# Cross-attention and recurrent layer, fp32: the order of v_w, the first value tile and the queries, and the place of a table load

**Trace summary.** The page is one execution under the profiler, slowest core; times in us unless marked ns, Lnnn a source line. Parts: engine busy times, 40 slices in busy tenths (PEclk is TensorE's granted clock), DMA queues, the critical chain, the costliest instruction groups (busy, mean ns, idle before and its releaser), DMA issues.

```text
span 159.4 us, 2759 instructions; the slowest of 8 cores (156.7 to 159.4 us)
## 1 busy us (share of the span) xinstructions
PE 148.4 (93%) x1047; PEld 119.4 (75%) x1047; DVE 99.8 (63%) x247; ACT 74.2 (47%) x190; POOL 34.5 (22%) x56
## 2 busy tenths in 40 slices
PE   7999958999997899999999899999989999999992
PEld 5389956668775768989896779999928645888981
DVE  0693295378696416586667567265999995536813
ACT  3240430078379306897776579044400580208710
POOL 1000060000082000000000100770499679200000
PEclk9999995699999879999999999999999999999999
DMA  5999999999896104999999940000000000000001
GB/s 118 237 300 337 328 358 329 337 288 207 258 298 251 76 4 139 305 317 327 319 325 337 372 183 2 4 0 2 0 2 4 0 0 0 0 4 0 0 0 51
DMA packets 4887, 25.57 MB, mean 160 GB/s; under 512 B 660, under 2 KB 989, under 8 KB 2442
## 3 DMA queue, kind: packets, MB, share of 16 engines
q1 hardware_dynamic: 4870, 25.40, 49.5%
q10 hardware_dynamic: 4, 0.00, 0.0%
HBM read 25.20 MB, written 0.20 MB: 159 GB/s over the span
## 4 chain that ended last, share of the span: by engine, by line
PE 76%; DVE 9%; ACT 7%; POOL 4%; issue 2%; DVEq 0%; ACTq 0%; POOLq 0%
PE PS L604 9%; PE PS L547 9%; PE PS L387 7%; PE PS L367 7%; PE PS L369 6%; PE PS L368 6%; POOL arena L1290 3%; PE PS L374 3%; PE PS L655 3%; PE PS L453 3%; PE PS L744 3%; PE PS L664 2%; ACT L772 2%; PE PS L641 2%; PE PS L587 2%; PE PS L490 2%
## 5 line engine op out<-in xcount | busy, mean ns | idle before, releaser
L547 PEld LDWEIGHTS PS<-arena 128*128 128x128 f32 x128 | 16.3, 191 | 1.7 <-issue 0.4
L1290 POOL TENSOR_TENSOR arena<-arena 128x400 f32<-128x400 f32 x15 | 15.3, 1041 | 10.1 <-ACT arena L924 7.3
L547 PE MATMUL PS<-arena 128*128 128x100 f32 x128 | 16.2, 273 | 0.3 <-DVE arena L1070 0.3
L794 ACT ACTIVATE arena<-arena 100x461 f32<-100x461 f32 x16 | 10.7, 674 | 12.0 <-DVE arena L1008 12.0
L604 PE MATMUL PS<-arena 128*128 128x100 f32 x128 | 15.9, 275 | 0.3 <-POOL arena L1277 0.3
L604 PEld LDWEIGHTS PS<-arena 128*128 128x128 f32 x128 | 15.5, 192 | 0.7 <-issue 0.6
L1165 DVE TENSOR_TENSOR_SCAN arena<-PS,arena 128x400 f32<-128x400 f32 x16 | 15.6, 978 | 0.0
L374 PE MATMUL PS<-arena 128*128 128x128 f32 x84 | 12.2, 293 | 1.0 <-POOL arena L1236 1.0
L374 PEld LDWEIGHTS PS<-arena 128*128 128x128 f32 x84 | 11.3, 205 | 2.0 <-POOL arena L1236 1.0
L1083 DVE TENSOR_TENSOR down_w_lo<-arena,down_w_hi 128x512 fp32r<-128x512 f32 x16 | 11.0, 687 | 0.5 <-ACT down_w_hi L849 0.4
L1159 DVE TENSOR_TENSOR arena<-PS,arena 128x396 f32<-128x396 f32 x16 | 8.8, 552 | 2.3 <-ACT arena L919 1.8
(11 more groups left out here) (191 smaller groups left out, 317.3 us busy)
## 6 DMA issues: line engine op xcount, KB each, us to landing
arena<-in_up_w SPq DMA_DIRECT2D x4, 1024.0 KB, 21.1
arena<-in_down_w SPq DMA_DIRECT2D x4, 1024.0 KB, 25.6
arena<-in_hk SPq DMA_DIRECT2D x4, 488.0 KB, 7.5
arena<-in_mix_w SPq DMA_DIRECT2D x1, 1280.0 KB, 8.8
arena<-in_q_w SPq DMA_DIRECT2D x2, 512.0 KB, 10.5
arena<-in_v_w SPq DMA_DIRECT2D x1, 1024.0 KB, 13.2
arena<-in_out_w SPq DMA_DIRECT2D x1, 1024.0 KB, 13.9
arena<-in_Wv SPq DMA_DIRECT2D x1, 1024.0 KB, 11.7
```

The costliest lines, as they stand in the source:

```text
L547: mm = pe.matmul(PS[:, UP_BANKS + j % 4, 0:T], up_w[:, j // UP_TILES, k, (j % UP_TILES) * P:(j % UP_TILES + 1) * P], normed[:, k, :], star ...
L794: act.activation(probs[g][0:T, j, :], S[0:T, hd % 4, :], ACT.Exp, scale=-1.0, bias=neg_max[0:T, hd:hd + 1], accum_out=row_sum[0:T, hd:hd + ...
L1290: pool.tensor_tensor(Z[:, t, :, :], Z[:, t, :, :], r32, ALU.mult).then_inc(p_pool, 1)
```

**Starting point.**

| what | value |
|---|---|
| time, median of 3 (lowest to highest) | 162.88 us (162.32 to 163.17) |
| the profiled execution's own time, and its span | 161.16 us, 159.4 us (core 6) |
| spans of the 8 cores | 156.7 to 159.4 us |
| granted TensorE clock, mean of each core | 0.968 (core 6) to 0.989 |
| granted clock from 24.6 to 30.3 us, by core | 0.72, 0.70, 0.70, 1.00, 0.70, 0.70, 0.50, 0.70 |
| granted clock from 56 to 62 us, by core | 1.00, 0.93, 1.00, 0.90, 1.00, 1.00, 0.83, 1.00 |
| PE, DVE, ACT, POOL busy, share of the span | 93%, 63%, 47%, 22% |
| share of PE in the chain that ended last | 76% |

**Reference program.**

```python
h = jnp.concatenate([x, latents], axis=1)                  # 361 + 100 rows
q = (latents @ q_w + q_b).reshape(b, k_len, NH, DH)
kv = (h @ kv_w + kv_b).reshape(b, p + k_len, NH, DH, 2)    # keys and values
kmat, v = (kv[..., 0], kv[..., 1])
attn = jnp.einsum('bkhd,bnhd->bhkn', q, kmat) / DH
attn = jnp.where(full_mask[:, None, None, :], attn, -jnp.inf)
attn = softmax(attn)
attn_out = jnp.einsum('bhkn,bnhd->bkhd', attn, v).reshape(b, k_len, H)
attn_out = attn_out @ out_w + out_b + residual
out = rmsnorm(attn_out, postnorm_w)
out = gelu(out @ mlp_w1 + mlp_b1) @ mlp_w2 + mlp_b2
...
```

**Change tried.** The load of v_w is issued ahead of q_w. ScalarE makes all four hi parts of v_w behind those of h, and VectorE all four lo parts, ahead of the rests of the keys; GpSimd takes none. TensorE computes the first value tile between the keys and the queries. The queries go to banks 5, 6, 7 and again 5, and the fourth waits until VectorE has taken the first; the second value tile waits for all four. VectorE stores the first value tile ahead of the splits of q. The load of the square root's table stands behind the last copy of attention.

```diff
-        K_BANKS, Q_BANKS, SCORE_BANKS, V_BANKS = 0, 4, 0, (4, 5, 4, 5)
+        K_BANKS, Q_BANKS, SCORE_BANKS, V_BANKS = 0, (5, 6, 7), 0, (4, 5, 4, 5)
...
@@ SyncE
             sp.dma_start(consts[:, 0:EARLY], d["vec"]).then_inc(c_in, 16)
+            sp.dma_start(flat(v_w_in), d["v_w"]).then_inc(v_in, 16)
             for half in range(2):
                 sp.dma_start(q_w[:, 2 * half:2 * half + 2, :, :].rearrange("p m k c -> p (m k c)"),
                              d["q_w"][half * P:(half + 1) * P, :]).then_inc(q_in[half], 16)
-            sp.dma_start(flat(v_w_in), d["v_w"]).then_inc(v_in, 16)
...
@@ TensorE
             def values(kt):
-                if kt < 2:
-                    pe.wait_ge(q_split, kt + 1)
+                if kt == 0:
+                    pe.wait_ge(v_bias_done, 1)
+                elif kt == 1:
+                    pe.wait_ge(q_split, KT)
                 else:
                     pe.wait_ge(v_out, kt - 1)
                 for k in range(KT):
                     if kt == 0:
-                        pe.wait_ge(vw_lo_dve if k % 2 else vw_lo_pool, k // 2 + 1)
+                        pe.wait_ge(vw_lo, k + 1)
...
+            def queries():
+
+                for m in range(KT):
+                    if m == 0:
+                        pe.wait_ge(mask_done, 1)
+                    if m >= len(Q_BANKS):
+                        pe.wait_ge(q_split, m - len(Q_BANKS) + 1)
+                    if m % 2 == 0:
+                        pe.wait_ge(q_in[m // 2], 16)
+                    for k in range(KT):
+                        mm = pe.matmul(PS[:, Q_BANKS[m % len(Q_BANKS)], 0:T], q_w[:, m, k, :], latents[:, k, :],
+                                       start=(k == 0), stop=(k == KT - 1))
+                    mm.then_inc(q_full_s, 1)
...
             values(0)
+            queries()
             scores(0)
             values(1)
...
@@ ScalarE
+            act.wait_ge(v_in, 16)
+            for k in range(KT):
+                act.copy(v_w[0][:, k, :], v_w_in[:, k, :]).then_inc(vw_hi, 1)
             act.wait_ge(c_in, 16)
...
             exps(3, (2, 3))
-            act.wait_ge(start_set, 6)
-            load_table(ACT.Sqrt)
             rinv_copy(1)
             turned(2, 2)
             turned(3, 0)
             turned(3, 2)
             rinv_copy(2)
             rinv_copy(3)
+            act.wait_ge(start_set, 6)
+            load_table(ACT.Sqrt)
...
@@ VectorE
+            for k in range(KT):
+                split_v(k)
             dve.wait_ge(c_in, 16)
-            key_rest(0)
-            key_rest(1)
-            dve.wait_ge(v_in, 16)
-            for k in range(KT):
-                round_v(k)
-            key_rest(2)
-            key_rest(3)
-            split_v(1)
-            for m in range(KT):
-                if m == 1:
-                    split_v(3)
+            for m in range(KT):
+                key_rest(m)
+            dve.wait_ge(v_bias_done, 1)
+            value_out(0)
+            for m in range(KT):
                 dve.wait_ge(q_hi, m + 1)
...
@@ GpSimd
-            for k in (0, 2):
-                pool.wait_ge(vw_hi, k + 1)
-                pool.tensor_tensor(v_w[1][:, k, :], v_w_in[:, k, :], v_w[0][:, k, :].bitcast(F32),
-                                   ALU.subtract).then_inc(vw_lo_pool, 1)
```

More of the change, by code:

```diff
@@ L291, in xattn_rwkv_kernel @@
         l1_in = {n: sem(f"{n}_in") for n, _ in L1W}
-        start_set, kw_hi, kw_lo, h_hi, h_lo, vw_hi, vw_lo_pool, vw_lo_dve = sems(
+        start_set, kw_hi, kw_lo, h_hi, h_lo, vw_hi, vw_lo = sems(
             "start_set", "k_w_rounded", "k_w_split", "h_rounded", "h_split", "v_w_rounded",
-            "v_w_split_by_pool", "v_w_split_by_vector")
+            "v_w_split")
         k_full, q_full_s, v_full, s_full, t_full, pv_full = sems(
@@ L382, in _, with keys @@
             pe.matmul(PS[0:T, ROW_BANKS[1], 0:NKEY], ones_row[:, 0:T], mask_row, start=True, stop=True).then_inc(row_spread, 1)
-            def keys(k, part_w, part_h):
-                for m in range(KT):
+            def keys(k, part_w, part_h, tiles=range(KT)):
+                for m in tiles:
                     mm = pe.matmul(PS[:, K_BANKS + m, 0:KW], k_w[part_w][:, k, m * P:(m + 1) * P], h2[part_h][:, k, :],
@@ L399, in _, with values @@
                 keys(k, 1, 0)
-            for m in range(KT):
-                if m == 0:
+            def values(kt):
+                if kt == 0:
                     pe.wait_ge(v_bias_done, 1)
-                    pe.wait_ge(mask_done, 1)
-                if m % 2 == 0:
-                    pe.wait_ge(q_in[m // 2], 16)
-                for k in range(KT):
[L408 to L412, removed]
-                if kt < 2:
-                    pe.wait_ge(q_split, kt + 1)
+                elif kt == 1:
+                    pe.wait_ge(q_split, KT)
                 else:
@@ L787, in _ @@
                 act.wait_ge(q_full_s, m + 1)
-                act.activation(q2[0][:, m, :], PS[:, Q_BANKS + m, 0:T], ACT.Identity, bias=col("q_b", m)).then_inc(q_hi, 1)
+                act.activation(q2[0][:, m, :], PS[:, Q_BANKS[m % len(Q_BANKS)], 0:T], ACT.Identity, bias=col("q_b", m)).then_inc(q_hi, 1)
             def exps(g, heads):
@@ L968, in _ @@
                     dve.tensor_copy(mask_add[0:T, :], PS[0:T, ROW_BANKS[1], 0:NKEY]).then_inc(mask_done, 1)
-            def round_v(k):
-                dve.tensor_copy(v_w[0][:, k, :], v_w_in[:, k, :]).then_inc(vw_hi, 1)
             def split_v(k):
@@ L975, in split_v @@
                 dve.tensor_tensor(v_w[1][:, k, :], v_w_in[:, k, :], v_w[0][:, k, :].bitcast(F32),
-                                  ALU.subtract).then_inc(vw_lo_dve, 1)
+                                  ALU.subtract).then_inc(vw_lo, 1)
             def key_rest(m):
@@ L981, in key_rest, with value_out @@
                                          ALU.add, ALU.subtract).then_inc(k_out, 1)
-            dve.wait_ge(c_in, 16)
-            key_rest(0)
-            key_rest(1)
-            dve.wait_ge(v_in, 16)
-            for k in range(KT):
-                round_v(k)
-            key_rest(2)
-            key_rest(3)
-            split_v(1)
+            def value_out(kt):
+                dve.wait_ge(v_full, kt + 1)
+                dve.tensor_tensor(V[0:KSZ[kt], kt, :], PS[0:KSZ[kt], V_BANKS[kt], :], v_bias[0:KSZ[kt], :],
+                                  ALU.add).then_inc(v_out, 1)
+            for k in range(KT):
+                split_v(k)
+            dve.wait_ge(c_in, 16)
             for m in range(KT):
-                if m == 1:
-                    split_v(3)
+                key_rest(m)
+            dve.wait_ge(v_bias_done, 1)
+            value_out(0)
+            for m in range(KT):
                 dve.wait_ge(q_hi, m + 1)
-                dve.scalar_tensor_tensor(q2[1][:, m, :], PS[:, Q_BANKS + m, 0:T], col("q_b", m), q2[0][:, m, :].bitcast(F32),
+                dve.scalar_tensor_tensor(q2[1][:, m, :], PS[:, Q_BANKS[m % len(Q_BANKS)], 0:T], col("q_b", m), q2[0][:, m, :].bitcast(F32),
                                          ALU.add, ALU.subtract).then_inc(q_split, 1)
@@ L1029, in attended @@
                 dve.tensor_tensor(attn[:, g, :], PS[:, PV_BANKS[g], 0:T], rinv_T[g], ALU.mult).then_inc(att_done, 1)
[L1031 to L1037, removed]
             rows(0, range(GH))
```

**Outcome.** The edit saved 4.8% of the run time.

The kernel took 155.39 us (median of 4 executions; 162.60 us before, also 4). The ratio to the kernel before is 0.9523, with a 95% interval of 0.9428 to 0.9617. The profiled execution took 154.84 us, with a span of 153.0 us (core 7); the eight cores took 151.2 to 153.0 us, and their mean granted clock was 0.998 to 1.000, where it had been 0.968 to 0.989.

A forecast was written before the change was run, and what follows sets the result against it. TensorE was taken to bound this stretch, standing still only where a copy holds it. On core 6, 2.5 + 2.4 + 1.3 = 6.2 us gained, some cores nearer 5: 156.8 us, 155.3 to 158.7 eight times in ten.

The forecast's parts named there:

- The first idle and the value tile behind it: On core 6, the 2.50 us idle before the first value tile and 2.4 us of half clock behind it both go.
- When v_w arrives and who rounds it: v_w, loaded in q_w's place, lands at about 15 us; four ScalarE copies and a last split ready it near 18 us.
- The rival, a late v_w that idles TensorE: v_w lands near 18 us, TensorE idles before the value tile, clock falls for tile and queries: 164 us; slower overall 0.03.
- The new order's waits: The fourth query tile's wait for a bank and second value tile's wait for four splits find VectorE done; no size given.
- The later weights: Later weights start loading relative to attention as before; out_w's later issue waits behind up_w anyway; no size given.
- The table load: Late in attention, the load moved behind the last copy gives back about 1.3 us of TensorE's 1.46 us wait.
- a clock loss may return elsewhere: Caveat to the sum on core 6: lost clock may come back at another, unnamed place; no size or chance given.

**Why the prediction of the gain came out too small.**

The prediction gave 156.8 us, with a range of 155.3 to 158.7 us; the ratio measured puts the kernel at 0.9523 of 162.88 us, 155.1 us, just below the range (the median over all four executions is 155.39 us).

**The main cause.** The kernel before had two idles of TensorE in this stretch: 2.50 us ahead of the first value tile, where it waits for VectorE, which first rounds v_w (2.49 us on core 6), stores the keys' rests and takes one of v_w's remainders; and 1.46 us late in attention, behind a table load of ScalarE. The first was followed on seven of eight cores by a stretch at 1.2 GHz instead of 2.4 GHz, the second on three. With both idles kept but filled by throwaway products, so that only the clock losses went, the kernel took 159.16 us, 0.9802 of before; the change, which removes the idles too, 0.9523. So about 3.2 us of the gain is clock and about 4.5 us comes with the idles themselves; their lengths add up to 3.96 us, which agrees within the intervals.

**The first idle and the value tile behind it: right.** The prediction took 2.5 us of idle and 2.4 us of half clock, 4.9 us, on core 6. On that core the stretch from the end of the keys to the scores took 11.61 us; after the change it takes 6.44 us on every core, 5.2 us less. For the whole kernel the part is worth 4.3 us: with the table load put back into the kernel after, so that only this part acted, the time was 0.9738 of before (0.9649 to 0.9827). The other cores had less to win: six spent about half a tile at 1.2 GHz (10.5 to 10.7 us), and one none (9.18 us).

**When v_w arrives and who rounds it: right.** The prediction had v_w at about 15 us and ready near 18 us; ScalarE began to round it at 14.80 us and the last remainder was there at 17.95 us. The rival, a late v_w that idles TensorE, takes its clock for tile and queries together and gives 164 us, did not come about, and a v_w near 18 us does not have that effect: with the load put back behind q_w it was there at 17.2 to 18.5 us, one core waited 1.27 us without losing its clock, the slowest 0.29 us, and the time was 155.34 us.

**The new order's waits: nearly right.** That the fourth query tile and the second value tile would find VectorE done was foreseen. The fourth query tile does not wait. The second value tile's weight load waits 0.40 us for the last split of q on every core, which moves its first product by 0.06 us. Which product stands first hardly matters: with the value tile behind the queries again the time was 155.48 us.

**The later weights: wrong, at no cost that shows.** The prediction had them start to load relative to attention as before. The load of the output weights is issued when the queries end: 7.9 us ahead of the first scores on core 6 before, 0.1 us behind them on core 7 after. As foreseen the later issue costs nothing: it landed at about 36 us both times, and no wait of TensorE for it shows in either trace.

**The table load: the step that failed, by its size.** The prediction gave back about 1.3 us for it, out of a wait of 1.46 us, and left the rest to the words that a clock loss may return elsewhere. Moved alone in the kernel before, it brought a ratio of 0.9769, 3.8 us; put back alone in the kernel after, it took back 3.5 us (0.9738 against 0.9523). The idle itself is 1.5 us of that, as seen on every core that kept its clock. The other 2 us or so are the half-clock stretch behind it, which the sum put at nothing. In the kernel before three of eight cores had it: 31.0, 31.4 (core 6) and 32.6 us from the scores to the residual, where the other five took 29.5 to 30.0 us. With the load put back in the kernel after, one core of eight had it in the profiled execution (31.1 against 29.5 us), and none had it with the load moved alone or with both idles filled. It could be seen beforehand: those three cores had a clock of 0.83 to 0.93 from 56 to 62 us, core 6 the lowest. The sum for core 6 took its first half-clock stretch and not its second.

**Why a loss on a few cores counts in full.** The time is that of the slowest core. Over 14 executions of the kernel before, cores with a mean clock of 0.989 had a median span of 157.4 us (53 cores), those with 0.978 or 0.979 one of 159.1 us (17), those with 0.968 one of 160.0 us (37), and the five that kept 1.000 one of 155.4 us. In 11 of the 14 a core at 0.968 set the time. A saving read from a typical core leaves such losses out.

On the gate itself the trace agrees with the Trainium skill, page "TensorE: Matmul & The Clock Gate", Part 1: "the default state is throttled, and activity releases the throttle". The value tile's products came 0.43 us apart behind the idle and 0.23 us apart at full clock, the levels of 1.2 and 2.4 GHz, and with throwaway products in both idles no core's mean clock was below 0.997.

The table load cost ScalarE 1.28 us, and its next instruction started 1.29 us behind the load's start. The Trainium skill, page "ScalarE: Activation LUTs", section "What ACT_TABLE_LOAD costs", gives the same 1283 ns, and a drain of about 1380 ns on top for a switch of sets. No such drain is seen here: the instruction ahead of the load ended 0.02 us before it and the next one started 0.01 us behind it, and the measurement decides.

**What to carry to other kernels.**

Price an idle of TensorE as the idle plus the stretch at half clock that may follow it, and on a program of several cores read both from the slowest core, not from a typical one: a stretch that only some cores lose still sets the time. To learn what part is clock, fill the idle with throwaway products that fit into it and leave every real wait in place; that takes a few lines. And when an engine is late for a bank, look for what it does in between that another, idle engine could have done earlier: here the order of TensorE's products hardly mattered, and what the kernel kept in its place was that the weights were rounded by then and that the tile had a bank of its own. Which of these two is needed was not tested.

**What was not expected of the hardware.**

An idle of TensorE of 1.13 us (core 6, with the table load put back in the kernel after) was followed by a half-clock stretch, while idles of 1.46 us on four other cores of the same execution were not, nor were those on seven cores of the kernel whose first idle was filled with 20 products. It varies from one execution to the next: with the table load put back 14 cores of 32 lost some clock, with the 20 products one of 56. Nor does the stretch always begin at once. On core 6 of the kernel before the idle ended at 52.41 us, and the clock fell some 2 us later:

```profile
52.00:54.00 2.00, 1.42 (x12) 1.25 (x12) 1.15 (x4) 0.85 (x2) 0.00 (x0) 1.00 0.31 131
54.00:56.00 2.00, 2.00 (x39) 1.77 (x38) 0.57 (x1) 0.49 (x1) 0.00 (x0) 0.67 0.03 8
56.00:58.00 2.00, 2.00 (x13) 1.10 (x5) 0.26 (x1) 0.39 (x2) 0.00 (x0) 0.50 0.00 0
```

Around that idle the engine's work was small transposes and products with other short waits. What decides between these cases is left open here.

The kernel after has a small wait left. On core 7 VectorE's spread of a reciprocal, 0.23 us elsewhere, took 1.17 us beside an addition by GpSimd, and TensorE waited 0.67 us:

```profile
44.75 2.50 POOL L1245 TENSOR_TENSOR arena<-arena 100x512 f32<-100x512 f32 x2 [43.45 <-DMA arena<-in_mlp_b]
...
44.94 1.17 DVE L1025 COPY arena<-arena 100x128 f32<-100x128 f32 x1
...
46.42 1.08 PE L495 MATMUL PS<-arena 128*100 128x256 f32 x4 [0.67 <-DVE arena L1036]
```

That addition waits for a bias whose load lands at a different time on each core. Beside it the spread took 0.56 to 1.01 us on four cores of the kernel before and 0.82 to 1.19 us on five of the kernel after; but on core 5 of the kernel after it took 0.23 us while the addition ran. That the addition stretches the copy is thus likely and not shown: no run tested it.
